# A degree count whose one-hots come partly from ScalarE's sign function, and four expert tiles of 128 rows

### Which function is being tuned?

```python
deg = zeros(6250).at[dst].add(1.0)            # dst: 100000 edges
d = deg / (6250 - 1)
feats = concat([d * W_deg + b_deg, (d * noise * 0.1 + d) * W_bet + b_bet,
                1 / (d + 1e-8) * W_clo + b_clo, sqrt(d) * W_eig + b_eig])
x = x + relu(feats @ W1 + b1) @ W2 + b2       # the graph layer
xn = layernorm(layernorm(x)) * gamma + beta
top_vals, top_idx = top_k(xn @ Wr + br, 2)    # 2 of 8 experts
w = softmax(top_vals)
for e in range(8):                            # 256 -> 512 -> 256
    y += (gelu(xn @ W1[e] + b1[e]) @ W2[e] + b2[e]) * w_full[:, e]
x = x + y
```

### Which lines change?

ScalarE makes, for 26 of the 50 chunks, sign(2 lo + 1 - 2j) for j = 0 to 63 in place of the one-hot of the low part; the table of these products is kept in a second PSUM bank, and half the difference of neighbouring columns is added to the first. The one-hots are laid out with the numbers contiguous and edges doubled in pairs, and the stationary operand is 128 columns wide in place of 98. The signs are kept in the space of w1r and w2h, so that the load of w1 is issued after the count and ScalarE's copy of w2 to w2h comes after 36 chunks. Tiles 23, 31, 39 and 47 of the 56 have 128 rows; the late table is made for two kinds of tiles. TensorE's, ScalarE's and VectorE's expert loops are split at tile 20, and TensorE's has 8 tiles in its body in place of 2.

```diff
-QUAD = 4
+PAIR = 2
+STEPS_A, STEPS_B = 16, 10
+PLAIN_A, PLAIN_B = 20, 4
+SMALL = 4
+SMALL_AT = 3
...
+        def rows_at(q, late):
+            return P if late and q == SMALL_AT else TILE
...
# SyncE
-            for k in range(KD):
-                sp.dma_start(w1r[:, :].rearrange(...)[:, :, k, :], w1[...]).then_inc(S["w1_in"], 16)
             sp.wait_ge(S["mix_split"], 1)
...
             for g in range(2, RINGS):
                 load_x(g)
+            sp.wait_ge(S["degree"], 1)
+            for k in range(KD):
+                sp.dma_start(w1r[:, :].rearrange(...)[:, :, k, :], w1[...]).then_inc(S["w1_in"], 16)
...
# ScalarE
-            act.wait_ge(S["w2_in"], 16)
-            for e in range(E):
-                act.copy(w2h[...], w2l[...].bitcast(F32)).then_inc(S["w2_high"], 1)
+            def steps(out, first, count):
+                for j in range(LO):
+                    made = act.activation(out[0:EP, :, j], dst_lo[0:EP, first:first + count, 0], ACT.Sign,
+                                          bias=edge[0:EP, j:j + 1], scale=2.0)
+                made.then_inc(S["steps_made"], 1)
+            act.wait_ge(S["numbers"], 4)
+            act.wait_ge(S["edges_ready"], 1)
+            steps(steps_a, 0, cols_a)
+            steps(steps_b, cols_a, cols_b)
...
+            act.wait_ge(S["onehot_used"], PLAIN_A + STEPS_A)
+            act.wait_ge(S["w2_in"], 16)
+            for e in range(E):
+                act.copy(w2h[...], w2l[...].bitcast(F32)).then_inc(S["w2_high"], 1)
             act.wait_ge(S["sqrt_in"], 1)
...
# VectorE
-            dve.tensor_copy(dst_lo[0:EP, :], lo_i[0:EP, :])
+            dve.tensor_copy(dst_lo[0:EP, :, :], lo_i[0:EP, :].unsqueeze(2).to_broadcast([EP, ECOLS, PAIR])).then_inc(S["edges_ready"], 1)
...
+            def onehots(first, b, low=True):
+                cols = bass.ds(first, OH_TILES)
+                hi, lo = [EP, OH_TILES, HI // PAIR, PAIR], [EP, OH_TILES, LO // PAIR, PAIR]
+                made = dve.tensor_tensor(oh_hi[0:EP, b, 0:OH_TILES * HI].rearrange("p (t j u) -> p t j u", t=OH_TILES, u=PAIR),
+                                         dst_hi[0:EP, cols, :].unsqueeze(2).to_broadcast(hi),
+                                         num_hi[0:EP, :, :].unsqueeze(1).to_broadcast(hi), ALU.is_equal)
+                if low:
+                    made = dve.tensor_tensor(oh_lo[0:EP, b, :, :]..., dst_lo..., num_lo..., ALU.is_equal)
+                made.then_inc(S["onehot"], 1)
...
-            then(dve.tensor_scalar(fw[:, 0, :], bank[0][0:HI, 0:LO], 1.0 / (N - 1), None, ALU.mult))
+            then(dve.tensor_copy(fw[:, 11, :], bank[1][0:HI, 0:LO]))
+            dve.tensor_tensor(fw[:, 10, 0:LO - 1], fw[:, 11, 0:LO - 1], fw[:, 11, 1:LO], ALU.subtract)
+            then(dve.tensor_tensor(fw[:, 10, LO - 1:LO], fw[:, 11, LO - 1:LO], fw[:, 11, 0:1], ALU.add))
+            then(dve.scalar_tensor_tensor(fw[:, 11, :], fw[:, 10, :], 0.5, bank[0][0:HI, 0:LO], ALU.mult, ALU.add))
+            then(dve.tensor_scalar(fw[:, 0, :], fw[:, 11, :], 1.0 / (N - 1), None, ALU.mult))
...
# TensorE
-                    mm = pe.matmul(bank[0][0:HI, 0:LO], oh_hi[0:EP, b, t // QUAD, :, t % QUAD],
-                                   oh_lo[0:EP, b, t // QUAD, :, t % QUAD], start=False, stop=False)
+                    mm = pe.matmul(bank[0][:, 0:LO], oh_hi[0:EP, b, t * HI:t * HI + P],
+                                   oh_lo[0:EP, b, t, :], start=False, stop=False)
...
+            def count_steps(c, b, made, first):
+                pe.wait_ge(S["onehot"], c + 1)
+                for t in range(OH_TILES):
+                    mm = pe.matmul(bank[1][:, 0:LO], oh_hi[0:EP, b, t * HI:t * HI + P],
+                                   made[0:EP, first + t, :], start=False, stop=False)
+                mm.then_inc(S["onehot_used"], 1)
...
# order: 20 plain chunks, 16 of signs, 4 plain, 10 of signs
...
-                        pe.matmul(o, w1cur[:, b, 0, cols], xth[:, b, k, :], start=(k == 0), stop=False)
+                        pe.matmul(o, w1cur[:, b, 0, cols], xth[:, b, k, 0:n], start=(k == 0), stop=False)
...
-                for h in range(2):
+                for h in range(n // P):
...
-            with pe.Fori(1, SLOT_TILES // 2 - 1) as i:
-                for q in range(2):
-                    expert_step(2 * i + q, q, 16 * i + 16 * ((q + 1) // 2 + 1))
+            with pe.Fori(0, (EARLY - 4) // 8) as i:
+                for q in range(8):
+                    expert_step(8 * i + 4 + q, q, 64 * i + 32 + 16 * ((q + 1) // 2 + 1))
+            with pe.Fori((EARLY - 4) // 8, (SLOT_TILES - 8) // 8) as i:
+                for q in range(8):
+                    expert_step(8 * i + 4 + q, q, 64 * i + 32 + 16 * ((q + 1) // 2 + 1), late=True)
```

More of the change, by code:

```diff
@@ L38 @@
 SIGNALS = """
-    dst_in small_in gnn_in zeroed numbers consts spare_sent bias_in bias_split bias_moved rows_zeroed
+    dst_in small_in gnn_in zeroed numbers edges_ready steps_made consts spare_sent bias_in bias_split bias_moved rows_zeroed
     beta_bc_ready w2_in w1_in b1_in b2_in mix_ps mix_copied mix_split mix_placed wrg_ready
@@ L72, in gnn_ffn_kernel @@
     CHUNKS = ECOLS // OH_TILES
-    assert EP * ECOLS == n_edges and CHUNKS * OH_TILES == ECOLS and CHUNKS == 6 * E + 2
+    assert EP * ECOLS == n_edges and CHUNKS * OH_TILES == ECOLS
+    assert CHUNKS == PLAIN_A + STEPS_A + PLAIN_B + STEPS_B and (PLAIN_A + STEPS_A) % 4 == 0 and PLAIN_A % 4 == 0 and PLAIN_B % 4 == 0
     REGION = NPAD + TILE
@@ L78, in gnn_ffn_kernel @@
     SPARE_AT = E * REGION
+    BIG = SLOT_TILES - SMALL
+    for k in range(E + 1):
+        assert (2 * N - k + (E - k) * (P - 1)) // TILE + max(k, SMALL) <= SLOT_TILES
     EARLY_GROUPS = GROUPS - 3
     EARLY = (2 * EARLY_GROUPS * GROUP * P - E * (TILE - 1)) // TILE // 2 * 2
+    assert SLOT_TILES - EARLY == 8 * SMALL + 4
     assert SLOT_TILES % 8 == 0 and EARLY_GROUPS == RINGS - 1 and EARLY >= 4 + E
@@ L355, in _, with load_slot @@
                     load_x(g + 2)
-            def load_slot(s, b):
+            def load_slot(s, b, n=TILE):
                 row = sp.value_load(slot_row[0:1, bass.ds(s, 1)], min_val=0, max_val=SPARE_AT)
+                if n == P:
+                    sp.dma_start(xg[:, b, 0, :], routed[bass.ds(row, P), :]).then_inc(xg_in[b], 16)
+                    return
                 sp.dma_start(xg[:, b, :, :], routed[bass.ds(row, TILE), :].rearrange("(p h) r -> p h r", h=2)).then_inc(xg_in[b], 16)
@@ L391, in _ @@
             sp.wait_ge(S["spare_sent"], 16)
-            load_slots(EARLY // 2, SLOT_TILES // 2)
+            with sp.Fori(0, SMALL) as i:
+                for q in range(8):
+                    s = 8 * i + EARLY + q
+                    sp.wait_ge(S["weight_ready"], s - 1)
+                    sp.wait_ge(S["xt_ps"], s - 1)
+                    load_slot(s, q % 2, rows_at(q, True))
+            load_slots(EARLY // 2 + 4 * SMALL, SLOT_TILES // 2)
             for b in range(2):
@@ L412, in _ @@
             for q, (t, n) in enumerate([(num_hi, HI), (num_lo, LO)]):
-                pool.iota(t, pattern=[[1, n], [0, QUAD]], base=0, channel_multiplier=0,
+                pool.iota(t.rearrange("p j u -> p (j u)"), pattern=[[1, n]], base=0, channel_multiplier=0,
                           allow_small_or_imprecise_dtypes=True).then_inc(S["numbers"], 1)
+            pool.memset(oh_hi[:, :, OH_TILES * HI:OH_HI], 0.0).then_inc(S["numbers"], 1)
+            pool.iota(edge, pattern=[[-2, LO]], base=1, channel_multiplier=0,
+                      allow_small_or_imprecise_dtypes=True).then_inc(S["numbers"], 1)
             then(pool.memset(vec_w, 0.0))
@@ L440, in _ @@
                                allow_small_or_imprecise_dtypes=True))
+            pool.wait_ge(S["mix_ps"], 2)
+            turns = order[:, 0:8 * SMALL].rearrange("p (i q) -> p i q", q=8)
+            for q, step, n, at in ((0, 7, SMALL_AT, 0), (SMALL_AT, 1, 1, 8 * SMALL), (SMALL_AT + 1, 7, 7 - SMALL_AT, SMALL_AT)):
+                then(pool.iota(turns[:, :, q:q + n], pattern=[[step, SMALL], [1, n]], base=at, channel_multiplier=0,
+                               allow_small_or_imprecise_dtypes=True))
+            then(pool.iota(order[:, 8 * SMALL:8 * SMALL + 4], pattern=[[1, 4]], base=7 * SMALL, channel_multiplier=0,
+                           allow_small_or_imprecise_dtypes=True))
             then(pool.memset(both[:], 0.0))
@@ L470, in carry_waits, with send_y @@
                 pool.tensor_tensor(fence[:], fence[:], fence[:], ALU.add).then_inc(S["carried"], 1)
-            def send_y(s, q, n, pair):
+            def send_y(s, q, n, pair, rows=TILE):
                 pool.wait_ge(S["y_ready"], 2 * s + 2)
@@ L484, in send_y @@
                 carry_waits(n)
-                for h in range(2):
+                for h in range(rows // P):
                     pool.indirect_dma_start(out=out[:, :], out_offset=bass.IndirectOffsetOnAxis(y_row[:, q, h:h + 1], 0),
```

(134 more changed lines are left out.)

142 lines of the change are left out of this document (76 added, 66 removed).

### What does the profiler show before the change?

How to read it: one execution, slowest core, us unless ns; L and a number is a source line. 1 busy time by engine, 2 the same in 40 slices (tenths; PEclk the granted TensorE clock), 3 DMA queues, 4 the chain that set the end, 5 groups by cost and what they waited for, 6 DMA issues and landing times.

```text
span 612.7 us, 15633 instructions
## 1 busy us (share of the span) xinstructions
PE 538.7 (88%) x4415; PEld 510.1 (83%) x4416; DVE 485.1 (79%) x1220; ACT 353.7 (58%) x788; POOL 323.8 (53%) x302
## 2 busy tenths in 40 slices
PE   3999974999998677989989989999999999999960
PEld 3999972777776577989989989999999998999960
DVE  5999997677778778778778878878888887887830
ACT  0060000565655564867767868777787787787730
POOL 6000010007777775788885664665464665565644
PEclk9999999999999568999989999999999999999995
DMA  3990008314774473666555544545555454454432
GB/s 64 289 353 2 0 1 243 116 64 170 235 241 156 149 240 86 149 144 133 122 92 84 93 74 79 92 71 95 77 89 83 69 98 74 73 98 71 76 44 35
DMA packets 58649, 69.26 MB, mean 113 GB/s; under 512 B 12931, under 2 KB 44877, under 8 KB 58494
## 3 DMA queue, kind: packets, MB, share of 16 engines
q0 software_dynamic: 21312, 27.65, 25.5%
q1 hardware_dynamic: 37310, 41.31, 24.0%
HBM read 32.05 MB, written 36.87 MB: 112 GB/s over the span
## 4 chain that ended last, share of the span: by engine, by line
PE 42%; DMA 16%; DVE 15%; issue 13%; POOL 7%; DVEq 2%; ACT 2%; POOLq 1%; ACTq 0%; SPq 0%
DMA out_dram<-arena,y_row 14%; PE bank L996 12%; POOL out_dram L486 5%; PE bank L1038 4%; PE bank L1106 4%; PE bank L1108 4%; PE bank L1107 4%; PE bank L1123 2%; PE bank L1124 2%; PE bank L1122 2%; PE bank L1056 2%; PE bank L1093 2%; DVE stats L847 1%; DVE arena L845 1%; DVE htl L907 1%
## 5 line engine op out<-in xcount | busy, mean ns | idle before, releaser
L486 POOL DMA_INDIRECT out_dram<-arena,y_row x112 | 194.3, 1735 | 35.2 <-issue 34.0
L575 ACT ACTIVATE hbuf<-bank,b1cur 128x256 f32<-128x256 f32 x224 | 99.7, 472 | 87.1 <-PE bank L1108 87.0
L1106 PE MATMUL bank<-xth,w1cur 128*128 128x256 f32 x448 | 131.8, 294 | 19.6 <-DVE xtl L896 19.2
L459 POOL DMA_INDIRECT routed<-arena,dest x98 | 101.7, 1038 | 76.8 <-DVE dest L778 47.2
L1122 PE MATMUL bank<-w2h,hth 128*128 x448 | 130.2, 291 | 0.0
L1108 PE MATMUL bank<-xth,w1cur 128*128 128x256 f32 x448 | 128.7, 287 | 0.0
L1107 PE MATMUL bank<-xtl,w1cur 128*128 128x256 f32 x448 | 128.7, 287 | 0.0
L1123 PE MATMUL bank<-w2l,hth 128*128 x448 | 125.9, 281 | 0.0
L1124 PE MATMUL bank<-w2h,htl 128*128 x448 | 125.8, 281 | 0.0
L1106 PEld LDWEIGHTS bank<-xth,w1cur 128*128 128x128 f32 x448 | 87.6, 196 | 24.9 <-issue 20.3
L1107 PEld LDWEIGHTS bank<-xtl,w1cur 128*128 128x128 f32 x448 | 87.9, 196 | 0.0
(11 more groups left out here) (179 smaller groups left out, 871.1 us busy)
## 6 DMA issues: line engine op xcount, KB each, us to landing
xg<-routed SPq DMA_DIRECT2D x56, 259.0 KB
arena<-in_x_dram SPq DMA_DIRECT2D x6, 896.0 KB, 7.2
w2l<-in_L_ffn_W_dram SPq DMA_DIRECT2D x1, 4096.0 KB, 18.7
w1r<-in_L_ffn_W_dram SPq DMA_DIRECT2D x2, 2048.0 KB, 20.8
out_dram<-arena SPq DMA_DIRECT2D x7, 512.0 KB, 3.4
routed<-pad_rows SPq DMA_DIRECT2D x9, 259.0 KB, 4.3
out_dram<-arena SPq DMA_DIRECT2D x6, 384.0 KB, 2.6
out_dram<-arena,y_row POOLq DMA_INDIRECT x112, 4.2
```

What stands on the lines that cost most here:

```text
L459: pool.indirect_dma_start(out=routed[:, :], out_offset=bass.IndirectOffsetOnAxis(dest[0:rows, g % RINGS, k, j:j + 1], 0), in_=ring[g % RIN ...
L486: pool.indirect_dma_start(out=out[:, :], out_offset=bass.IndirectOffsetOnAxis(y_row[:, q, h:h + 1], 0), in_=ybuf[:, q % 2, h, :], in_offse ...
L575: act.activation(hbuf[:, b, m, :], bank[2 + 2 * b + m // 2][:, (m % 2) * TILE:(m % 2 + 1) * TILE], ACT.Gelu, bias=b1cur[:, b, m:m + 1]).th ...
L1106: pe.matmul(o, w1cur[:, b, 0, cols], xth[:, b, k, :], start=(k == 0), stop=False)
```

### What were the times without the change?

| what | value |
|---|---|
| median of 3 runs | 618.25 us |
| profiled execution, own time | 614.76 us |
| its span | 612.7 us |
| TensorE matmul busy | 538.7 us (88%) |
| VectorE busy | 485.1 us (79%) |
| ScalarE busy | 353.7 us (58%) |
| GpSimd busy | 323.8 us (53%) |
| degree count, first comparison to last matmul | 9.8 to 87.9 us |
| w1 load, 2 transfers of 2 MB | 20.8 us to landing (median) |

### Did it help?

| | before | after |
|---|---|---|
| median | 618.43 us | 676.94 us |
| range | 616.58 to 618.74 | 673.57 to 679.91 |
| span of the profiled execution | 612.7 us | 671.9 us (own time 673.57 us) |

What follows compares the result with a forecast made beforehand. VectorE was taken to bound the degree count and TensorE the expert stage. 618.25 - 17 (count) + 2.5 (casts, small operations) + 2 (w1 wait) + 2 (late table) - 4.5 (small tiles) = 603 us, range 594 to 613.

Steps and rivals of the forecast that it cites:

- the price of the signs: Degree count, ScalarE: 0.42 us per 256-column sign, 27 us for 64, some 22 us for 64 of 160; ready near 36 and 59 us.
- the slower side: Whole kernel: the outcome that the change makes it slower, given a chance of 0.08.
- The rival of half the rate: Degree count, VectorE: comparison with pairs of equal numbers runs at half the rate, about 59 us more, 662 us; slower had 0.08.
- A count of 61 us in place of 78: Degree count: 24 whole chunks 37.2 us plus 26 with the first comparison alone 23.9 us, so 17 us less.
- wider casts and small operations behind it: Behind the degree count: wider casts and four small operations give back about 2.5 us.
- layer 1 matmuls of half the width: Expert stage, small tiles: 24 matmuls of 128 columns each, with no gain promised from half the width.
- the rival of twice the time: Expert stage: narrow fp32r matmuls at twice the time of wide ones, about 5 us of loss, near 612 us; no chance of its own.
- that of half: Expert stage: narrow matmuls take half the time, kernel 597 us; no chance of its own.
- I allow 2 us of waiting: Behind the count: loading w1 (4 MB) beside the loads of x and the first stores costs 2 us.
- Four tiles save at most 6.5 us: Expert stage, TensorE the limit: 1.6 us less per small tile; more expert changes take back perhaps 2, leaving 4.5 us.
- the longer table: VectorE's path: the longer late table costs 2 us.
- the drains at more expert changes: Expert stage: scatters drain before the next expert at more changes, taking back perhaps 2 us.

### Why was the prediction wrong?

**The main cause.** The change hands 26 of 50 chunks to ScalarE, which writes its sign results one bf16 every 128 bytes. Written so, a sign function of 256 columns took 1.15 us and one of 160 columns 0.71 us, and the 128 of them kept ScalarE busy for 120 us, far longer than the whole count had taken (78 us). TensorE and VectorE waited for them, and the kernel went from 618.43 to 676.94 us. With the same functions, inputs and sizes, but results in runs of four neighbours (8 bytes), the two took 0.40 and 0.32 us and the kernel 611.36 us, beside 616.07 us for the kernel before on the same chip: the slowdown of 9.6% was gone, and 0.7% gained. This is shown, not argued.

**The step that failed** is the price of the signs: "A row pair of 256 elements took 0.84 us, 0.42 each: 64 of these are 27 us, and 64 of 160 columns some 22 us, so they are ready near 36 and 59 us". The row it was read from is a gelu that writes its 256 results side by side. The duration was right for that form (0.40 and 0.32 us measured with solid rows or runs of four) and wrong for the form in the diff, `out[0:EP, :, j]` in a layout with j innermost. The signs were ready at 83.6 and 129.6 us. With spread results 64 signs of 256 columns took 73.82 us, 1153 ns each, and 64 of 160 columns 37.50 + 2.66 + 5.49 = 45.65 us (the pieces in the chain of waits), 713 ns each: (1153 - 713) / 96 = 4.6 ns for each further element, against (402 - 320) / 96 = 0.85 ns in runs of four. The prediction said of this place "That fits, barely" and yet gave the slower side only 0.08, and it looked for the danger in VectorE's layout.

The Trainium skill bears on this step: "SBUF — State Buffer", in the section "Door 1: The DMA port swizzle", says that SBUF has 16-byte lines, that accesses need at least two hits in a line to run at full rate, and that one can stride for free as far as 8 elements of bf16. For ScalarE's writes the traces agree in direction: one element per line cost 4.6 ns each, and with four in a line there was no cost over a solid row; no run here writes two to a line. For TensorE's reads they differ, and the measurement decides: 64 moving columns 8 bytes apart, two to a line, took 0.060 us from one matmul to the next at the upper clock, contiguous ones 0.029 us. That the line is the mechanism is not shown; that the place of the results set the time is.

**Steps that held, or nearly.**
- VectorE's comparisons kept their rate in the paired layout: 973 and 691 ns, before 967 and 683. The rival of half the rate (662 us) did not occur; 677 us came from another engine.
- A count of 61 us in place of 78 was forecast, 17 us less, with 2.5 us given back by wider casts and small operations behind it. With runs of four the first comparison came 0.6 us later, the last matmul of the count ended at 73.0 us in place of 87.9, 14.9 us earlier, and the degree table was first used at 74.5 in place of 88.0 us, 13.6 us earlier. The step from there to the graph layer took 1.6 us more. So 12 us came of the expected 14.5.
- No gain was forecast from layer 1 matmuls of half the width: narrow fp32r matmuls came every 0.11 us, wide ones every 0.118. Neither the rival of twice the time nor that of half occurred. (The first was added up too low: 4 tiles x 24 matmuls x 0.118 us are 11 us more, so 614 us and not 612.)

**A term that was left out, and came out well by luck.** The forecast of the count prices VectorE alone: "In the degree count VectorE sets the pace". The chain of waits of the kernel before runs through TensorE's own matmuls there:

```profile
10.60 24.28 PE bank L996 x256
...
37.63 50.28 PE bank L996 x544
```

800 matmuls at 0.093 us are 75 us of the 78, so the two engines were level, and with matmuls of the old pace no saving of VectorE's could have shortened the count by 17 us. The change made them faster as well: 0.053 us each or less in the chunks without signs, 0.060 us in those with signs in runs of four. No sum of the prediction has this.

**Terms that were mis-sized.**
- "I allow 2 us of waiting" for the w1 load, moved from the start to just behind the count. Its 4 MB stood in the queue ahead of the first stores of the graph layer, whose landing ScalarE needs; it cost 5.5 us of waiting there. With the signs in runs of four and this load issued later as well, the kernel took 604.01 us beside 614.18 for the kernel before on the same chip, 10.2 us less; with the signs alone mended it took 611.36 beside 616.07, 4.7 us less. The stage from the first matmul of the graph layer to the first gelu fell from 129.6 to 123.7 us.
- "Four tiles save at most 6.5 us", of which 4.5 us were counted, less 2 us for the longer table. The small tiles alone took 615.04 us beside 616.07, a net gain of 1 us where 2.5 was summed. The work did go: TensorE was busy 5.1 us less in the expert stage. But behind each of the four it then waited for VectorE's split of the input of the second tile on, 5.5 us together against less than 0.1 us before. The prediction took TensorE as the only limit of this stage and gave VectorE's time for the tiles behind no term. The longer table, for whose 2 us the prediction named no row, is followed by a wait of 5.2 us in place of 3.6, some 1.5 us more. What the drains at more expert changes cost was not isolated.

With the signs' layout and the place of the w1 load mended, the kernel's 604.01 us lie near the 603 us of the sum, but that is partly luck: this chip is faster. Against the kernel before on it, 10.2 us were saved, and the sum had 15. The 5 us that are missing lie mainly in the count and in the small tiles.

### What carries over to other kernels?

Before a price is taken from a row of the trace, compare the form of the operand as well as its size: the step of the output access pattern is part of the cost. A layout between two engines is a bargain between the writer and the reader: one bf16 each 128 bytes cost ScalarE 1.15 us in place of 0.40, a solid row for ScalarE cost TensorE 0.112 us a matmul in place of 0.061. Runs of four cost ScalarE nothing and left TensorE just fast enough for VectorE's pace, though not at its best (0.029 us with contiguous columns at the upper clock). Where two engines are level, price both. When a load is moved away from a quiet stretch, look at which short transfers stand behind it in the same queue.

### What did the runs show of the hardware?

- ScalarE: spreading bf16 results at 128 bytes multiplied the time of a 256-column activation by 2.9 (1.15 against 0.40 us in runs of four or in a solid row). The 1.15 us held also from 60 to 80 us, where no other engine was active.
- TensorE, 64 moving bf16 columns, 128 contiguous stationary ones: from the start of one matmul to the next 0.111 us when the columns are read 512 bytes apart, 0.110 us at 320 bytes and 0.060 us at 8 bytes (the last two the same at either clock); contiguous 0.053 us at the lower clock (from 129.7 us in the changed kernel) and 0.029 us at the upper (from 133.2 us).
- Stationary operand: with 98 bf16 columns in steps of 8 bytes and moving columns 8 bytes apart, a matmul followed the last after 0.093 us; with 128 contiguous ones and the same moving step, after 0.060 us, at either clock. The stationary operand made the difference; its width and its step changed together, and no run separates them. The Trainium skill's "TensorE: Matmul & The Clock Gate", in "Weight-path perf modes — Fast Weight Load (FWL) and DoubleRow", says that the fast weight load is on when the number of weights is 128 and the type is not fp32, which is in line with it.
- An fp32r matmul over 128 columns costs nearly what one over 256 does (0.11 against 0.118 us at the upper clock) when each brings new weights.
- The granted clock of a stretch ahead of the first clock entry of a trace is not to be trusted. In the changed kernel the table reads 1.00 from 60 to 80 us, where TensorE did nothing, but the first entry begins at 88.8 us: the same matmuls came every 0.053 us from 83.7 us on and every 0.029 us from 88.8 us on, as at the lower and the upper level later. From 100 to 120 us, where TensorE had 32 matmuls, it reads 0.50, the lower of the two levels, 1.2 GHz.
